# A graph network kernel: the first normalisation moves beside the loading of the index tables, and the search for slot nodes into the first sweep

### What is the reference?

```python
h = relu(layernorm(x)); x = x + relu(concat([h, mean_over_dst(h[src])]) @ W + b)     # layer 0
h = relu(layernorm(x)); out = relu(h @ lin0_w.T + lin0_b); hid = out
w_e = (relu(e_feat @ en1_w.T + en1_b) @ en2_w.T + en2_b).reshape(-1, 32, 32)         # layer 1
for _ in range(6):
    m = relu(segment_sum(einsum('ei,eio->eo', out[src], w_e), dst) + conv_bias)
    hid = gru(m, hid); out = hid
x = x + out
h = relu(layernorm(x)); x = x + (1 + eps) * h + segment_sum(relu(h[src] + e_feat), dst)   # layer 2
h = relu(layernorm(x)); x = x + segment_sum(dis[src] * w * dis[dst] * h[src], dst)        # layer 3, with loops
```

### What was edited?

In the first block, x is loaded on ScalarE's queue and no longer on SyncE's. VectorE normalises it as soon as it is there, ahead of the work on the tables; ScalarE takes the root, stores the normalised rows in `feat`, and issues the two element-by-element loads of `row_idx` behind that store. The block ends when all of these have landed.

The second block keeps the maximum, the reduction over partitions and the flags. The search goes into the first sweep: after each group's own work VectorE does two of the 156 steps, with its copy of the nodes and its scratch in a PSUM bank. At group 84 SyncE stores the result in 13 transfers, and from group 86 on one transfer a group, 16 in all, reads it back in turned order, 10 columns of 120 single elements each. The turning on TensorE is gone, and the third block keeps the weights of the edge network. The branch for other data (`is_dense < 1`) does the search for itself; it isn't taken here.

```diff
@@ first block @@
-                    sp.dma_start(xcur[:, :, :].rearrange("p (c b) d -> p c (b d)", b=CB),
-                                 x.rearrange("(c p b) d -> p c (b d)", p=P, b=CB)).then_inc(s_in, 16)
...
+                @block.scalar
+                def _(act):
+                    act.dma_start(xcur[:, :, :].rearrange("p (c b) d -> p c (b d)", b=CB),
+                                  x.rearrange("(c p b) d -> p c (b d)", p=P, b=CB)).then_inc(s_x, 16)
+                    act.wait_ge(s_pw, 1)
+                    act.activation(rstd[:, :], rstd[:, :], ACT.Sqrt, bias=ln_eps[:, 0:1], scale=1.0 / D).then_inc(s_ac, 1)
+                    act.wait_ge(s_nm, 1)
+                    act.dma_start(feat.rearrange("(c p b) d -> p c (b d)", p=P, b=CB),
+                                  hcur[:, :, :].rearrange("p (c b) d -> p c (b d)", b=CB)).then_inc(s_ft, 16)
...
+                        for q in range(2):
+                            first_tile = GT * ROW_PERIOD + GT - 1 - q
+                            act.dma_start(row_idx[:, q, :],
+                                          src_t.rearrange("p t -> t p")[
+                                              first_tile:first_tile + GT * ROW_PERIOD * (n_row_tiles - 1) + 1:
+                                              GT * ROW_PERIOD, :]).then_inc(s_ri, 16)
+                    act.wait_ge(s_ri, 32)
+                    act.wait_ge(s_ft, 16)
...
-                    dve.wait_ge(s_in, 16 * 19)
+                    dve.wait_ge(s_x, 16)
+                    (the nine steps of the normalisation of xcur into hcur)
+                    dve.wait_ge(s_in, 16 * 18)
@@ second block @@
-                    for r in range(RB):
-                        for w in range(W):
-                            last = dve.scalar_tensor_tensor(junks[:, w % 4, :], rank[:, r, :], float(w), fnode[:, r, :],
-                                                            ALU.is_equal, ALU.mult, accum_out=slotn[:, r, w:w + 1])
...
-                    (13 stores of slotn to slotnode0)
@@ first sweep, SyncE @@
+                        if kind == 0 and s == SLOTS_AT:
+                            sp.wait_ge(k_sn, 1)
+                            for r in range(RB):
+                                n = min(128, T - 128 * r)
+                                sp.dma_start(slotnode0[0:1, 128 * r * W:(128 * r + n) * W].rearrange(
+                                    "o (t w) -> (o t) w", w=W), slotn[0:n, r, :]).then_inc(k_st, 16)
+                        if kind == 0 and 0 <= s - SLOTS_AT - 2 < 16:
+                            at = 10 * (s - SLOTS_AT - 2)
+                            n = min(10, G - at)
+                            sp.wait_ge(k_st, 16 * RB)
...
+                                sp.dma_start(slotcol[:, at:at + n],
+                                             slotnode0[0:1, at * SL:(at + n) * SL].rearrange("o (g a) -> (o a) g", a=SL)
+                                             ).then_inc(k_sl, 16)
@@ first sweep, VectorE @@
+                    def slot_nodes(s):
+                        for k in range(2 * s, min(2 * s + 2, RB * W)):
+                            r, w = divmod(k, W)
+                            if w == 0:
+                                link(dve.tensor_copy(ps[7][:, 128:128 + EDGES], fnode[:, r, :]))
+                            at = 256 + EDGES * (w % 2)
+                            last = dve.scalar_tensor_tensor(ps[7][:, at:at + EDGES], rank[:, r, :], float(w),
+                                                            ps[7][:, 128:128 + EDGES], ALU.is_equal, ALU.mult,
+                                                            accum_out=slotn[:, r, w:w + 1])
+                            if w % 2 == 1:
+                                link(last)
+                            if k == RB * W - 1:
+                                dve.memset(ps[7][:, 128:129], 0.0).then_inc(k_sn, 1)
@@ third block @@
-                    norm(dve, link, 1)
...
-                    dve.tensor_copy(slotcol[:, 0:128], ps[0][0:SL, 0:128])
-                    dve.tensor_copy(slotcol[:, 128:G], ps[0][0:SL, 128:G])
...
-                    (two loads of slotnode0, two transposes, two loads of row_idx)
-                    store_whole(sp, feat, 1)
+                    sp.wait_ge(e_w1, 2 + 16 * 4)
```

More of the change, by code:

```diff
@@ L36 @@
 CN = P * CB
+SLOTS_AT = 84
 ROW_PERIOD = 8
@@ L105, in bass_gnn @@
         pool_tick = sb("pool_tick", [1, 4])
-        zrow = sb("zrow", [1, 256])
         bd_a = sb("bd_a", [128, 4 * D])
@@ L116, in bass_gnn @@
         bias_hh = sb("bias_hh", [P, 3 * D])
+        fnode = sb("fnode", [128, RB, EDGES])
+        rank = sb("rank", [128, RB, EDGES])
+        slotn = sb("slotn", [128, RB, W])
+        n_row_tiles = (G - 2) // ROW_PERIOD
+        row_idx = sb("row_idx", [n_row_tiles, 2, EDGES], i32)
         ps = [ctx.enter_context(nc.psum_tensor(f"bank{k}", [128, 512], f32)) for k in range(8)]
@@ L161, in bass_gnn @@
             drow_i = sbp("drow_i", [128, RB, EDGES], i32)
-            fnode = sbp("fnode", [128, RB, EDGES])
-            rank = sbp("rank", [128, RB, EDGES])
-            slotn = sbp("slotn", [128, RB, W])
             junk = sbp("junk", [128, EDGES])
+            zrow = sbp("zrow", [1, 256])
             junks = sbp("junks", [128, 4, EDGES])
@@ L185, in bass_gnn @@
             s_bd = sem("diagonals_in")
+            s_x, s_pw, s_ac, s_nm, s_ft, s_ri = [sem(n) for n in (
+                "first_x_in", "first_squares_summed", "first_root_taken", "first_x_normed", "first_features_stored", "row_table_indices_in")]
             lastspan = sbp("lastspan", [1, 1])
@@ L236, in _ @@
                     sp.wait_ge(s_bd, 16 * 28)
+                @block.scalar
[7 more added lines that the diff above has]
+                                  hcur[:, :, :].rearrange("p (c b) d -> p c (b d)", b=CB)).then_inc(s_ft, 16)
+                    with nc.allow_non_contiguous_dma(reason="one transposed index table"):
+                        for q in range(2):
[6 more added lines that the diff above has]
+                    act.wait_ge(s_ft, 16)
                 @block.gpsimd
@@ L268, in _ @@
                     link(dve.memset(junk[:, :], 1.0))
-                    dve.wait_ge(s_in, 16 * 19)
+                    dve.wait_ge(s_x, 16)
+                    spread_d = lambda t: t[:, :, None].to_broadcast([P, NB, D])
+                    link(dve.tensor_reduce(mean[:, :], xcur[:, :, :], AX.X, ALU.add))
+                    link(dve.tensor_scalar(mean[:, :], mean[:, :], 1.0 / D, None, ALU.mult))
+                    link(dve.tensor_tensor(hcur[:, :, :], xcur[:, :, :], spread_d(mean), ALU.subtract))
+                    link(dve.tensor_tensor(tmp[:, :, :], hcur[:, :, :], hcur[:, :, :], ALU.mult))
+                    dve.tensor_reduce(rstd[:, :], tmp[:, :, :], AX.X, ALU.add).then_inc(s_pw, 1)
+                    dve.wait_ge(s_ac, 1)
+                    link(dve.reciprocal(rstd[:, :], rstd[:, :]))
+                    link(dve.tensor_tensor(hcur[:, :, :], hcur[:, :, :], spread_d(rstd), ALU.mult))
+                    dve.tensor_scalar(hcur[:, :, :], hcur[:, :, :], 0.0, None, ALU.max).then_inc(s_nm, 1)
+                    dve.wait_ge(s_in, 16 * 18)
                     dve.tensor_tensor(w_t[:, :], src_idx[:, :], tcol_i[:, :], ALU.not_equal)
@@ L346, in _ @@
                     dve.tensor_reduce(rmax[:, :], rank[:, :, :], AX.XY, ALU.max).then_inc(s_rm, 1)
-                    for r in range(RB):
-                        for w in range(W):
-                            last = dve.scalar_tensor_tensor(junks[:, w % 4, :], rank[:, r, :], float(w), fnode[:, r, :],
-                                                            ALU.is_equal, ALU.mult, accum_out=slotn[:, r, w:w + 1])
-                            if w % 4 == 3:
-                                link(last)
-                    dve.memset(junks[:, 0, 0:1], 0.0).then_inc(s_sz, 1)
                     dve.wait_ge(s_ra, 1)
@@ L367, in _ @@
                     link(dve.tensor_copy(dense[:, :], okf[:, 0:1]))
[L369 to L376, removed]
             nc.all_engine_barrier()
@@ L388, in bass_gnn, with _ @@
             neg = sbp("neg", [1, SL])
+            s_cg = sem("dve_chain_slots")
             with nc.If(is_dense < 1):
                 nc.all_engine_barrier()
+                with nc.Block() as block:
+                    @block.vector
+                    def _(dve):
+                        link = Chain(dve, s_cg)
+                        for r in range(RB):
+                            for w in range(W):
+                                last = dve.scalar_tensor_tensor(junks[:, w % 4, :], rank[:, r, :], float(w), fnode[:, r, :],
+                                                                ALU.is_equal, ALU.mult, accum_out=slotn[:, r, w:w + 1])
+                                if w % 4 == 3:
+                                    link(last)
+                        dve.memset(junks[:, 0, 0:1], 0.0).then_inc(s_sz, 1)
+                    @block.sync
```

(30 more changed lines are left out.)

### What does the profiler show before the change?

One profiled execution on the slowest core, in us unless ns is written; L12 is line 12 of the kernel. 1 busy time (PEld: TensorE's weight loads), 2 busy tenths in 40 slices (PEclk: granted clock), 3 DMA queues, 4 the chain that ended last, 5 costly groups with the idle time before them and its releaser, 6 DMA issues. The chain is left out here.

```text
span 17926.3 us, 383264 instructions
## 1 busy us (share of the span) xinstructions
PE 13312.1 (74%) x105838; PEld 9694.1 (54%) x105838; DVE 7341.6 (41%) x14846; ACT 6239.6 (35%) x17806; POOL 13103.3 (73%) x13855
## 2 busy tenths in 40 slices
PE   4777788888888888888888888888888433333333
PEld 3666566665666566665666566656666333333333
DVE  2111255554555455554555455545555322221111
ACT  0111155554554455544555455544555100000000
POOL 4777677776777677777777677767777677777777
PEclk9999999998999899998999899999999655555555
DMA  2222222222222222222222222222222111111111
GB/s 73 83 83 83 76 70 71 71 72 64 71 71 70 66 69 72 71 68 66 72 70 71 64 71 72 71 66 69 72 70 71 38 31 31 31 25 17 17 17 17
DMA packets 983032, 1091.10 MB, mean 61 GB/s; under 512 B 517469, under 2 KB 829672, under 8 KB 980904
## 3 DMA queue, kind: packets, MB, share of 16 engines
q1 hardware_dynamic: 500856, 734.87, 13.2%
q0 software_dynamic: 442848, 227.62, 8.6%
q10 hardware_dynamic: 37200, 103.86, 1.6%
HBM read 919.58 MB, written 145.58 MB: 59 GB/s over the span
## 5 line engine op out<-in xcount | busy, mean ns | idle before, releaser
L1127 POOL DMA_INDIRECT xg<-feat,src_idx x12314 | 11657.6, 947 | 4159.2 <-issue 3978.6
L1321 PE MATMUL bank<-xm,ehg 128*128 128x384 f32 x18756 | 7018.4, 534 | 1443.3 <-DVE xm L1160 1443.0
L1160 DVE SCALAR_TENSOR_TENSOR xm<-bank,rank_t,xg 128x384 f32<-128x384 f32 x9378 | 5453.2, 613 | 2643.9 <-PE bank L1321 1410.9
L1321 PEld LDWEIGHTS bank<-xm,ehg 128*128 128x128 f32 x18756 | 3838.5, 209 | 4145.5 <-issue 1164.1
L1496 ACT ACTIVATE gb<-bank 128x384 f32<-128x384 f32 x9378 | 4598.4, 492 | 3278.3 <-PE bank L1321 3214.1
L1382 PE MATMUL bank<-xg,gb 128*128 128x32 f32 x6252 | 1390.3, 401 | 2442.3 <-DVE xg L1189 1238.8
L1382 PEld LDWEIGHTS bank<-xg,gb 128*128 128x128 f32 x6252 | 1357.1, 331 | 2489.4 <-issue 2198.9
L1127 POOL DMA_INDIRECT gb<-feat,src_idx x1525 | 1443.1, 946 | 580.1 <-issue 461.3
L1471 ACT ACTIVATE cp<-bank 128x32 f32<-128x32 f32 (+1 forms) x471 | 93.2, 198 | 4800.7 <-PE bank L1389 3992.4
L1340 PE MATMUL bank<-gb,w 128*32 128x120 f32 x60288 | 1749.3, 268 | 6.8 <-ACT tp L1513 6.8
L1504 ACT ACTIVATE sx<-bank 32x36 f32<-32x36 f32 (+1 forms) x3768 | 704.2, 187 | 2535.7 <-PE bank L1351 2502.0
(11 more groups left out here) (178 smaller groups left out, 5667.9 us busy)
## 6 DMA issues: line engine op xcount, KB each, us to landing
ehg<-ehid SPq DMA_DIRECT2D x942, 640.0 KB
rows_in<-feat SPq DMA_DIRECT2D x21888, 0.1 KB
xg<-feat,src_idx POOLq DMA_INDIRECT x12314
rows_in<-feat ACTq DMA_DIRECT2D x7296, 0.1 KB
ehid<-ehg ACTq DMA_DIRECT2D x157, 640.0 KB
eft<-in_ef_t SPq DMA_DIRECT2D x157, 160.0 KB
ehg<-in_ef_e SPq DMA_DIRECT2D x157, 160.0 KB
gb<-feat,src_idx POOLq DMA_INDIRECT x1525
```

What stands on the lines that cost most here:

```text
L1127: pool.indirect_dma_start(out=xe[:, g % 4, j, 0:D], out_offset=None, in_=feat_in[:, :], in_offset=bass.IndirectOffsetOnAxis(ap=src_idx[:, ...
L1160: dve.scalar_tensor_tensor(xm[:, t % 4, :].rearrange("p (i w) -> p i w", w=W), ps[7][:, None, 0:W].to_broadcast([128, D, W]), rank_t[:, t: ...
L1321: pe.matmul(ps[t % 3][:, 0:D * W], lhsT=ehg[:, b, KF * j:KF * j + KF], rhs=xm[:, t % 4, :], start=True, stop=True).then_inc(e_pt, 1)
```

### What were the times without the change?

| what | before |
|---|---|
| median of 3 runs | 17903.16 us (17895.3 to 17908.28) |
| profiled execution, its own time | 17928.15 us |
| its span in the trace | 17926.3 us |
| TensorE busy | 13312.1 us (74%) |
| GpSimd busy | 13103.3 us (73%) |
| VectorE busy | 7341.6 us (41%) |
| ScalarE busy | 6239.6 us (35%) |
| gathers of the first sweep (line 1127, into gb) | 1443.1 us busy, 1,525 of them |
| first gather starts at | 162.44 us |

### Faster or slower?

About level: a run takes 0.14% less time than it did.

The changed kernel takes 17875.42 us (median of 20 runs, 17869.17 to 17885.68) against 17900.56 us before in 20 runs: 25.1 us less, a ratio of 0.9986 with a 95% interval of 0.998 to 0.9992. The forecast was 17848 us, a saving more than twice as large.

What follows compares the result with a forecast made beforehand. Bounds: up to 162.44 us a chain of loads, vector work and barriers, then GpSimd's gathers, one every 1.25 us. 17903 - 58 (earlier gathers) + 3 (sweep) = 17848 us, 8 times in 10 between 17828 and 17874.

Steps and rivals of the forecast that it cites:

- x would land near 20 us: First block: x, alone on its queue, lands near 20 us, by the 15 to 20 us its bytes took before.
- The first block would end at 82 us: First block's end: taken as 82 us, between 75 (store and row tables overlapped) and 88 (one after the other).
- From the end of the first block to the first gather it would take 22 us: Ahead of the sweep: maximum, all-reduce and flags some 9 us, barrier and register loads about 4, weight loads about 9.
- The search and the third block's work would leave the path ahead of the sweep: Before the first gather: search, its store, index tables, normalisation and feature store removed; with the longer first block, 58 us saved.
- Two search steps a group would cost the sweep some 3 us: First sweep: two search steps a group add about 0.5 us on mostly idle VectorE, and lag, some 3 us.
- The way to a slower kernel: First sweep: 16 element loads at 7.7 us each hold up SyncE, +72 us, or 17917 us; chance of slower 0.03.

### Why was the prediction wrong?

The prediction forecast 17848 us (17828 to 17874), faster by over 0.2%; 17875.4 us was measured, 0.14% faster. The direction was right, the size was not: it put the first gather at 104 us, and it came at 125.7; it gave the first sweep 3 us more, and the gaps between its gathers grew by 9.1.

**The main cause of the small gain.** Of the change's two halves only one pays. With the search left in the sweep and the normalisation, its store and the row index tables put back where they were, the kernel took 17876.1 us, the same as the changed kernel; with the search put back in the second block and the rest of the change kept, it took 17911.2 us, no less than the kernel before (17904.8 us beside them). Moving the normalisation lengthened the first block by 46.3 us and shortened the third by 44.5. Of the 46.3 us, 20.8 are the normalisation itself, since x landed no earlier than the table work used to start; the other 25.5 are a longer wait at the block's end, and its reason is an overlap that was lost. Before, the row index tables, loaded one element at a time, ran from 113 to 143 us under the normalisation (115 to 136), and only the store of the normalised rows stood alone. After the change the tables stand in one queue behind that store, and the store waits for the normalisation, so the tables run from 71 to 105 us, and from 78.6 us on every engine waits for them. With the two table loads issued on SyncE's queue ahead of the store, so that they start at 36 us under the normalisation again, the block ended 17.8 us earlier and the kernel took 17859.4 us.

**x would land near 20 us: wrong, the first step that failed.** The forecast took the 15 to 20 us that x needed before and started them at zero because x had a queue of its own. It landed at 34.56 us, about when the table work could start before (34.60). Before, x ran behind the big index tables and its packets took 15.5 us (11.1 to 26.6); on its own queue they ran beside those of the tables from the first microseconds and took 31.9 (1.8 to 33.7), while the tables' packets started until 18.7 us instead of 11.2. From 4 to 12 us 304 and 253 of x's packets started in 4 us, from 28 to 32 us, with the tables in, 805. So the 20.8 us from x's landing to the start of the table work (55.39) were added in full, where the forecast had counted 6.4 (34.6 to 41). A kernel with x ahead of the index tables was not run, so what an earlier x would save is open.

**The first block would end at 82 us: mis-sized, at 105.8.** The forecast weighed 75 us, with store and row tables overlapped, against 88, one after the other, and took a value between them, though both table loads were issued by one queue behind the store. The dearer case came true. Its 88 us become 102 with x 14 us later, and the tables took 33.9 us instead of 31, since the row stores ran beside them from 73 to 80 us.

**From the end of the first block to the first gather it would take 22 us: nearly right.** It took 19.9 (105.8 to 125.7).

**The search and the third block's work would leave the path ahead of the sweep: right.** The stretch from the maximum to the third block fell by 38.5 us, the one from there to the first gather by 44.5.

**Two search steps a group would cost the sweep some 3 us: too little, and for the wrong reason.** The gaps between the gathers grew by 9.1 us, from 17.9 to 27.0. With no search step in the sweep they were 30.8, and up to group 77, where the search steps run, they were 0.4 us with them and 0.2 without. So VectorE's added work is not the cause. Of the 9.1 us, 3.4 fall in the 40 us where SyncE issues its burst of 13 stores, 7.04 us long, ahead of a load that VectorE and then TensorE wait for; 3.0 fall beside the element loads.

**The way to a slower kernel, 16 element loads that hold SyncE up by 4.5 us each, did not come about.** (The forecast's own figures, 9 and 7.7 us of issues in a group of 12.5, give 4.2.) Their issue took SyncE 0.4 to 1.85 us each (median 0.69), and the gaps of the gathers beside them grew by 3.0 us in all, not by 72.

### What carries over to other kernels?

A piece of work that is moved to an earlier block has to be followed with everything that waits on it: here the normalisation moved ahead, but the slow element loads were queued behind its store, and a transfer that had been free under vector work became the end of the block. Issue slow transfers that depend on nothing early, ahead of those that wait for computed data; but what is queued behind them waits too, as the row stores did when the table loads went ahead of them on SyncE's queue: they held the block to 88 us. A queue of its own need not bring a load earlier: beside the index tables x landed later than it had behind them. When a change has two halves, take each back alone: here the search's half gained 29 us by itself and the other added nothing to it. A burst of transfers in a steady sweep, issued ahead of a load on which other engines wait, delays them; spreading it over groups would be the thing to try, and was not run here.

### What did the runs show of the hardware that was not expected?

- A queue of its own did not bring x earlier: issued at 0.81 us, it landed at 34.56, its last packet at 33.7 us where it had been at 26.6 behind the tables in one queue.
- An issue can hold its engine: the two loads of 2,432 single elements kept ScalarE's sequencer for 34.11 us behind the feature store, and SyncE's for 14.83 us with nothing large in front of them.
- Loads of single 4-byte elements ran at 680 packets in 4 us, 5.9 ns each, when alone, and at 136 in 4 us beside a store from another queue; that store took 19.6 us instead of 15.0.
- The search step on operands partly in PSUM took 0.29 to 0.33 us, the one in SBUF 0.28 to 0.29; reading its accumulator took 0.14 us instead of 0.08.
